# ScalarE's order of work in the update stage of a two-layer graph network: roots and first norm between two halves of a tanh

**Profile.** How to read it: one execution, slowest core, us unless ns; L and a number is a source line. 1 busy time by engine, 2 the same in 40 slices (tenths; PEclk the granted TensorE clock), 3 DMA queues, 4 the chain that set the end, 5 groups by cost and what they waited for, 6 DMA issues and landing times. The chain is left out here.

```text
span 8075.5 us, 154461 instructions
## 1 busy us (share of the span) xinstructions
PE 4827.9 (60%) x27831; PEld 4418.8 (55%) x27832; DVE 3727.6 (46%) x8516; ACT 666.3 (8%) x776; POOL 5906.8 (73%) x6154
## 2 busy tenths in 40 slices
PE   5333434444444444444567767777777777877877
PEld 3333333344444444444556666666667777777774
DVE  4333333344444444444634444444445555555557
ACT  1000000000000000000111111111111111111115
POOL 4777777777777777777367777777777777777766
PEclk6655566666666666676788888888888998999998
DMA  4222222222222222222444444444444444444442
GB/s 159 57 56 57 56 56 56 56 57 57 56 56 56 57 56 57 56 57 56 135 149 138 135 142 135 138 138 138 139 135 139 139 134 142 134 139 142 134 124 83
DMA packets 451304, 808.89 MB, mean 100 GB/s; under 512 B 178985, under 2 KB 242639, under 8 KB 448623
## 3 DMA queue, kind: packets, MB, share of 16 engines
q0 software_dynamic: 193856, 397.40, 19.2%
q1 hardware_dynamic: 157944, 342.49, 12.7%
q10 hardware_dynamic: 98746, 62.62, 2.7%
HBM read 756.91 MB, written 45.03 MB: 99 GB/s over the span
## 5 line engine op out<-in xcount | busy, mean ns | idle before, releaser
L358 POOL DMA_INDIRECT G<-hr,idx x3029 | 2883.3, 952 | 980.7 <-issue 972.5
L790 POOL DMA_INDIRECT mG<-hs,mmeta_sb x3029 | 2858.2, 944 | 950.5 <-issue 906.4
L509 PE MATMUL ps<-G,S 128*128 128x128 f32 x6064 | 1286.8, 398 | 1764.6 <-DMA G<-hr,idx 1680.3
L509 PEld LDWEIGHTS ps<-G,S 128*128 128x128 f32 x6064 | 1209.6, 305 | 1833.3 <-issue 942.7
L1003 PE MATMUL ps<-Hd,ST 128*128 x6256 | 1047.4, 336 | 929.9 <-DVE ST L886 920.8
L1003 PEld LDWEIGHTS ps<-Hd,ST 128*128 128x128 f32 x6256 | 961.5, 243 | 1085.2 <-issue 1085.2
L969 DVE TENSOR_TENSOR pre<-ps,mG 128x1024 f32<-128x1024 f32 (+1 forms) x391 | 465.6, 1191 | 1326.5 <-DMA mG<-hs,mmeta_sb 1118.1
L431 DVE TENSOR_SCALAR S<-ps,rel,w_sb 128x128 f32<-128x128 f32 x3128 | 1033.1, 404 | 14.3
L1009 PE MATMUL ps<-A,mS 128*128 128x129 f32 x6256 | 834.1, 290 | 0.0
L1009 PEld LDWEIGHTS ps<-A,mS 128*128 128x128 f32 x6256 | 811.1, 209 | 0.0
L997 PE MATMUL ps<-w1e_sb,ea 128*128 128x256 f32 x3128 | 741.5, 380 | 9.3 <-DMA ea<-in_edges 9.3
(11 more groups left out here) (131 smaller groups left out, 2640.2 us busy)
## 6 DMA issues: line engine op xcount, KB each, us to landing
dst_all<-in_dst_row SPq DMA_DIRECT2D x391, 512.0 KB
ea<-in_edges SPq DMA_DIRECT2D x391, 256.0 KB
mGH<-hs ACTq DMA_DIRECT2D x6164, 0.5 KB
GH<-hr SPq DMA_DIRECT2D x6144, 0.5 KB
GH<-hr ACTq DMA_DIRECT2D x6144, 0.5 KB
mGH<-hs SPq DMA_DIRECT2D x6144, 0.5 KB
G<-hr,idx POOLq DMA_INDIRECT x3029
mG<-hs,mmeta_sb POOLq DMA_INDIRECT x3029
```

What stands on the lines that cost most here:

```text
L358: nc.gpsimd.indirect_dma_start(out=G[s % RING][:, u * P:(u + 1) * P], out_offset=None, in_=hr, in_offset=bass.IndirectOffsetOnAxis(ap=idx[ ...
L509: last = nc.tensor.matmul(out, onehot[:, u * P:(u + 1) * P], rows, start=(u == 0), stop=(u == GROUP - 1))
L790: nc.gpsimd.indirect_dma_start(out=G[s % RING][:, u * P:(u + 1) * P], out_offset=None, in_=hs, in_offset=bass.IndirectOffsetOnAxis(ap=meta ...
```

**Starting point.**

| what | us |
|---|---|
| time before, median of 3 runs | 8069.07 (8067.14 to 8079.42) |
| the profiled execution: its own time | 8077.28 |
| the profiled execution: span | 8075.5 |
| ScalarE busy in the span | 666.3 (8%) |
| TensorE busy in the span | 4827.9 (60%) |
| VectorE busy in the span | 3727.6 (46%) |
| GpSimd busy in the span | 5906.8 (73%) |

**Task.**

```python
def _layernorm(x, axis=-1, eps=1e-05):
    m = jnp.mean(x, axis=axis, keepdims=True)
    v = jnp.var(x, axis=axis, keepdims=True)
    return (x - m) / jnp.sqrt(v + eps)

# second layer, behind the edge messages:
    aggregated = aggregated / jnp.clip(count, 1.0)[:, None]
    gate_in = jnp.concatenate([node_features, aggregated], axis=-1)
    gate = jax.nn.sigmoid(gate_in @ Wg + bg)
    transform = jnp.tanh(gate_in @ Wt + bt)
    updated = gate * node_features + (1.0 - gate) * transform
    mu = jnp.mean(updated, axis=-1, keepdims=True)
    var = jnp.var(updated, axis=-1, keepdims=True)
    normed = (updated - mu) * jax.lax.rsqrt(var + 1e-05)
    return normed * gamma + beta
...
x = _layernorm(x + _L1_gnn_ref(...), axis=-1)
```

**Patch.** ScalarE's order is changed, nothing else: `tanh` is called for one unit at a time; the roots and the first norm of chunk c come between the two tanh units of chunk c + 1, and the copy of chunk c + 2 and the store of chunk c - 2 come behind the second unit.

```diff
--- before.py
+++ after.py
@@ -1222,13 +1222,13 @@
                     act.wait_ge(z_done, 2 * (c - 2) + 2)
                 nc.scalar.activation(VT[c % 2][:, :], tps, ACT.Copy).then_inc(vT_ready, 1)
 
-            def tanh(c):
-                for h, (first, end) in enumerate(UNITS):
-                    q = 2 * c + h
-                    act.wait_ge(z_done, q + 1)
-                    z = zps[q % 3][:, 0:end - first, :]
-                    nc.scalar.activation(z[:, :, D:2 * D], z[:, :, D:2 * D], ACT.Tanh).then_inc(tanhs, 1)
-                    nc.scalar.activation(z[:, :, 0:D], z[:, :, 0:D], ACT.Tanh, scale=0.5).then_inc(tanhs, 1)
+            def tanh(c, h):
+                first, end = UNITS[h]
+                q = 2 * c + h
+                act.wait_ge(z_done, q + 1)
+                z = zps[q % 3][:, 0:end - first, :]
+                nc.scalar.activation(z[:, :, D:2 * D], z[:, :, D:2 * D], ACT.Tanh).then_inc(tanhs, 1)
+                nc.scalar.activation(z[:, :, 0:D], z[:, :, 0:D], ACT.Tanh, scale=0.5).then_inc(tanhs, 1)
 
             def deviation1(c):
                 act.wait_ge(stats1, c + 1)
@@ -1257,18 +1257,21 @@
             act.dma_start(has_row.rearrange("o (b n) -> (o b) n", b=BLOCKS), hasT[:, :]).then_inc(has_stored, 16)
             copy_T(0)
             copy_T(1)
-            tanh(0)
+            tanh(0, 0)
+            tanh(0, 1)
             for c in range(CHUNKS):
                 if c + 1 < CHUNKS:
-                    tanh(c + 1)
-                if c + 2 < CHUNKS:
-                    copy_T(c + 2)
+                    tanh(c + 1, 0)
                 deviation1(c)
-                if c >= 2:
-                    store(c - 2)
                 if c >= 1:
                     deviation2(c - 1)
                 first_norm(c)
+                if c + 1 < CHUNKS:
+                    tanh(c + 1, 1)
+                if c + 2 < CHUNKS:
+                    copy_T(c + 2)
+                if c >= 2:
+                    store(c - 2)
             store(CHUNKS - 2)
             deviation2(CHUNKS - 1)
             store(CHUNKS - 1)
```

**Forecast.** The prediction took the loop from ScalarE's copy through TensorE to the next copy as the bound: 3.5 us plus 0.5 for slower TensorE, over twelve chunks 48 us, plus 2 at the end, about +50: 8119 us, range 8100 to 8142.

**After the run.** Slower: a run takes 0.62% more time than it did.

| | us, median | lowest to highest | runs |
|---|---|---|---|
| before | 8068.17 | 8065.35 to 8079.42 | 6 |
| after | 8118.02 | 8116.06 to 8123.11 | 6 |

The ratio of after to before is 1.0062, with a 95% interval of 1.0049 to 1.0074: the change makes the kernel slower by about 50 us. The profiled execution of after took 8119.66 us and has a span of 8117.8 us.

What follows compares the result with a forecast made beforehand.

Steps and rivals of the forecast that it cites:

- What bounds the stage: Last stage: ScalarE's copy, TensorE's transposes and products, the second half's tanh and the next copy form a 13.1 us loop.
- The work that enters the loop, +3.5 us a chunk: Last stage: roots, first norm and table load enter the copy loop, second product's wait is hidden; 16.6 us a chunk.
- The table loads: ScalarE, last stage: still two table loads for each chunk, no work removed; the load back takes 1.3 us.
- The slower TensorE, +0.5 us a chunk: Copy to tanh: a third of the chunks take 9.11 us instead of 7.62, so the period grows by another 0.5.
- The end, +2 us: Kernel's end: the last tanh stands behind a norm and a table load, 4.1 us, of which perhaps half shows.
- The way to the other side: Last stage: if GpSimd's chain set the pace, an earlier norm returns its 34.3 us wait, 8035 us; faster given 0.02.

**Why the prediction was right.**

The prediction was 8119 us, in a range of 8100 to 8142; 8118.02 us was measured.

The main cause of the slowdown: ScalarE's copy of the transposes, which TensorE needs before it may begin the next chunk, came to stand behind the roots, the first norm and two table loads. The loop through copy, transposes, products, tanh and copy grew from 13.1 us in a usual chunk to 17.1 (on average from 13.28 to 17.16), and twelve chunks follow one another in it. With the copy alone put back ahead of the norm, the kernel took 8073.82 us, beside 8074.32 us for the kernel before on the same chip: all of the loss was gone. With only the copy left behind the norm and both tanh ahead of it, it took 8143.01 us, more than the change itself.

- **What bounds the stage.** The prediction took the loop from copy to copy, 13.1 us, as what paces the stage, and read it out of the code and out of one chunk of ScalarE's timeline, not out of the busy shares (no engine was full) nor out of the chain, which went through GpSimd there. That held, though not in every chunk: the copies of the kernel before lie 11.5 to 18.6 us apart, five of eleven times 13.1.
- **The work that enters the loop, +3.5 us a chunk.** It was summed from the kernel before: tanh 1.1, roots with table load and scale 2.08, norm 2.80, table load 1.3, less the 3.81 us between the two units' products, which disappear behind it. The trace after has 1.09, 2.07, 2.80 and 1.29, less 3.81: +3.44 us.
- **The table loads.** The prediction counted two in each chunk before and after, and the traces agree, with two more at the end after (27 in the stage, 25 before); what changed is that both lie in the loop now. The page "ScalarE: Activation LUTs" of the Trainium skill, section "What ACT_TABLE_LOAD costs", states about 1283 ns for the load and about 1380 ns more of drain for a switch of sets. The trace agrees with the first figure (1.28 us each) and shows no such drain in the kernel after: the norm ends at 7988.44, the load starts at 7988.46, and the tanh starts at 7989.75, 1.31 us from end to start.
- **The slower TensorE, +0.5 us a chunk.** The size was right by luck, the picture was not. The prediction took a third of the chunks at 9.11 us from the copy's end to the tanh and the rest at 7.62; a third was a guess. In fact nearly every chunk after took 8.1 us. Before, 7.62 was the figure of five chunks in twelve; four took 6.2 us, and three 8.8, 9.1 and 12.2. The means are 7.74 us before and 8.21 after, so the term came to +0.47. The granted clock was 0.50 for the 4.5 us behind an idle wait of 5.3 us. With TensorE kept busy in that wait by 21 extra matmuls, the stretch was 6.03 us, so the slow clock costs 2.1 us a chunk after; in the usual chunk before, it already cost about 7.62 - 6.03 = 1.6 us (clock 0.62 over the 4.5 us behind the wait). The page "TensorE: Matmul & The Clock Gate" of the Trainium skill, section "HAM oscillation — how this bites in real kernels", describes a loop in which each pass waits long enough for the clock to fall and so starts each pass cold. By that rule the loss returns with every chunk, and the trace agrees: behind each of the eleven waits of 5.32 us in the kernel after, the seven transposes took 1.73 us; before, behind nine waits of 1.86 us, they took 0.95 or 0.96 us seven times.
- **The end, +2 us.** The prediction took half of what stands ahead of the last tanh, a norm and a table load, as time lost at the end. This term missed, in its sign too: from the first unit's tanh of the last chunk to the end of the span it is 34.3 us before and 32.6 after, 1.7 us less. The last tanh did come later, but before the change VectorE, busy without a gap, was what the end waited for. Counted from that first tanh, the residual of the chunk before the last starts at 12.73 us before and at 11.90 after and takes 1.88 and 1.06 us, and the last first norm starts at 17.02 and 15.38. Why the residual takes less is not shown.
- **The way to the other side.** The prediction named a rival: if GpSimd's chain set the pace, an earlier norm would give back the 34.3 us that GpSimd waits for it, and the time would be 8035 us. It put the rival aside because the wait would only mirror the loop. The outcome speaks against the rival: in a usual chunk the norm now starts 3.15 us behind the first unit's tanh instead of 7.58, and yet the kernel is slower. But GpSimd was not far from setting the pace. Its scaled messages, which the transposes need as well, were ready only 0.30 us ahead of the copy in a usual chunk before, and in two chunks the transposes waited 3.07 us for them. With the copy put back ahead of the norm and only the second tanh behind it, GpSimd's wait fell to 12.1 us and the time did not move (ratio 0.9999). That does not show that the wait had been slack, because another loop of 13.05 us, through the norm, the second tanh and VectorE, then set the pace. What an earlier norm alone would give back is not shown.

The sum by the traces is 46.5 us for twelve chunks less 1.7 at the end, 44.8 us. Where both kernels ran on one chip beside the run with 21 extra matmuls, the change cost 8120.31 - 8074.84 = 45.5 us. The two spans differ by 42.3 us, as the stage also began 2.5 us earlier in the trace of after. The medians of the result differ by 49.9 us. The profiled execution of before (8077.28 us) lies 9.1 us above its median there, but only 3.0 above the 8074.32 us of the same kernel in the experiments; that of after lies 1.6 above its own. The predicted +50 thus met a measured difference that is itself 45 to 50 us, by the set of runs; what makes the sets differ is not settled.

**What to carry to other kernels.**

On an engine that works in a fixed order, first find which of its instructions another engine waits for in order to begin the next round (here a copy of 0.93 us), and put nothing ahead of it that can stand behind it. Walk that loop with durations from the timeline, and look at several rounds, as they can differ. The route of the chain need not show the loop: here it ran through GpSimd, whose result came 0.30 us ahead of the copy, and yet a late copy cost 4 us a chunk. Look also for the loop that comes next: with the copy early again, one through the norm and VectorE took 13.05 us. When a change lengthens a wait of TensorE, add the slower clock after it to the bill.

**What the runs showed of the hardware that was not expected.**

- Idle time before the matmuls and slow transposes behind it went together in all eleven waits of 5.32 us of the changed kernel (1.73 us for seven), and 4.8 us of matmuls whose results nobody uses, in a wait of 5.3 us, made the kernel 24.5 us faster. Part of the loss can be bought back without touching the cause.
- One 128-column f32 matmul is recorded as two passes of about 0.113 us at full clock (72 passes in 8.1 us for 36 matmuls), where a transpose of the same size is recorded as one of 0.137 us (seven in 0.96 us), by which the extra work had been sized.
- In the kernel before, nine waits of the same length, 1.86 us, were followed by seven transposes in 0.95 or 0.96 us (seven times), 1.34 us and 1.46 us (once each): there, the length of the wait alone did not say how fast TensorE went on.
